# Gram reads and pair splits of a recommendation tower: the loop order of six access patterns

### What is the reference?

```python
e = jnp.stack([tbl_f[ids[:, f]] for f in range(27)], axis=1)      # 2048 x 27 x 128, float32
inter = jnp.einsum('bfd,bgd->bfg', e, e)                          # one 27 x 27 Gram matrix per sample
z = jnp.concatenate([e.reshape(2048, -1), inter[:, TRIU_I, TRIU_J]], axis=1)   # 3456 + 351
h = jnp.concatenate([z, dense_ctx], axis=1)                       # + 16
h = jnp.maximum(h @ W_top1 + b_top1, 0.0)                         # 512
h = jnp.maximum(h @ W_top2 + b_top2, 0.0)                         # 256
y = h @ W_top3                                                    # 1
```

### What was edited?

The four functions read and write the same elements; the order in which an instruction walks through them is another. A Gram read walked with the 27 features innermost: neighbours in PSUM, and 128 bytes apart in `d_feat`. It now walks with the four samples innermost: 1,024 bytes apart in PSUM, and neighbours in `d_feat`. A pair split walked with the 32 values of `t` innermost: neighbours in PSUM and 16 bytes apart in `th` and `tl`. It now walks with the four values of `j` innermost: 128 bytes apart in PSUM and neighbours in `th` and `tl`.

```diff
--- before.py
+++ after.py
@@ -431,8 +431,8 @@
                         act.wait_ge(pack_done, c)
                 for j in range(Q):
                     a = FP * j
-                    d = d_feat[a:a + FP, :, q * Q:(q + 1) * Q].rearrange("p g t -> p t g")
-                    nc.scalar.mul(d, gram[q % 2][a:a + FP, :, 0, a:a + NF], 0.5).then_inc(gram_half, 1)
+                    d = d_feat[a:a + FP, :, q * Q:(q + 1) * Q]
+                    nc.scalar.mul(d, gram[q % 2][a:a + FP, :, 0, a:a + NF].rearrange("p t g -> p g t"), 0.5).then_inc(gram_half, 1)
 
             def pack(c):
                 act.wait_ge(full_done, 2 * (c + 1))
@@ -444,8 +444,8 @@
             def pairs_high(c):
                 act.wait_ge(pair_turned, c + 1)
 
-                nc.scalar.copy(th[:, 0:KT, :].rearrange("p k (t j) -> p k j t", j=Q),
-                               misc_turn[:, 0:KT, :].rearrange("p k (j t) -> p k j t", j=Q)).then_inc(pair_high, 1)
+                nc.scalar.copy(th[:, 0:KT, :].rearrange("p k (t j) -> p k t j", j=Q),
+                               misc_turn[:, 0:KT, :].rearrange("p k (j t) -> p k t j", j=Q)).then_inc(pair_high, 1)
 
             def relu1(par, c):
                 act.wait_ge(acc_done, c + 1)
@@ -534,8 +534,8 @@
                 for j in range(Q):
                     a = FP * j
                     dve.wait_ge(gram_half, c * (QUADS * Q) + q * Q + j + 1)
-                    d = d_feat[a:a + FP, :, q * Q:(q + 1) * Q].rearrange("p g t -> p t g")
-                    ins = nc.vector.tensor_tensor(d, gram[q % 2][a:a + FP, :, 1, a:a + NF], d, ALU.add)
+                    d = d_feat[a:a + FP, :, q * Q:(q + 1) * Q]
+                    ins = nc.vector.tensor_tensor(d, gram[q % 2][a:a + FP, :, 1, a:a + NF].rearrange("p t g -> p g t"), d, ALU.add)
                 ins.then_inc(gram_read, 1)
 
             def fill_full(c):
@@ -552,9 +552,9 @@
 
             def pairs_low(c):
                 dve.wait_ge(pair_high, c + 1)
-                nc.vector.tensor_tensor(tl[:, 0:KT, :].rearrange("p k (t j) -> p k j t", j=Q),
-                                        misc_turn[:, 0:KT, :].rearrange("p k (j t) -> p k j t", j=Q),
-                                        th[:, 0:KT, :].rearrange("p k (t j) -> p k j t", j=Q).bitcast(F32),
+                nc.vector.tensor_tensor(tl[:, 0:KT, :].rearrange("p k (t j) -> p k t j", j=Q),
+                                        misc_turn[:, 0:KT, :].rearrange("p k (j t) -> p k t j", j=Q),
+                                        th[:, 0:KT, :].rearrange("p k (t j) -> p k t j", j=Q).bitcast(F32),
                                         ALU.subtract).then_inc(pair_low, 1)
 
             def h1_low(c):
```

### What did one profiled run look like?

The page is one execution under the profiler, slowest core; times in us unless marked ns, Lnnn a source line. Parts: engine busy times, 40 slices in busy tenths (PEclk is TensorE's granted clock), DMA queues, the critical chain, the costliest instruction groups (busy, mean ns, idle before and its releaser), DMA issues.

```text
span 584.3 us, 9652 instructions
## 1 busy us (share of the span) xinstructions
PE 528.2 (90%) x2689; PEld 485.9 (83%) x2689; DVE 373.0 (64%) x799; ACT 317.7 (54%) x745; POOL 415.5 (71%) x436
## 2 busy tenths in 40 slices
PE   2879899898999989899998989999898999989894
PEld 1768789797988979798897979989797998978773
DVE  6777647476574747657474765747476485748592
ACT  6986446274544627454462745446274454628371
POOL 6777777777777777777777777777777777777400
PEclk9999899999999999999999999999999899999998
DMA  7882122221222222121221212122221212212100
GB/s 221 263 244 70 52 51 56 52 55 51 56 53 51 54 51 54 50 55 51 53 53 51 54 50 55 51 53 54 51 54 50 55 50 55 54 51 56 32 2 1
DMA packets 24530, 37.60 MB, mean 64 GB/s; under 512 B 12864, under 2 KB 13776, under 8 KB 24512
## 3 DMA queue, kind: packets, MB, share of 16 engines
q0 software_dynamic: 13824, 28.34, 18.4%
q1 hardware_dynamic: 10688, 9.05, 5.4%
HBM read 37.35 MB, written 0.01 MB: 64 GB/s over the span
## 4 chain that ended last, share of the span: by engine, by line
PE 60%; DMA 14%; POOL 11%; issue 5%; DVE 5%; ACT 4%; POOLq 1%; SPq 0%; DVEq 0%
PE acc L256 13%; PE acc L257 11%; PE acc L258 11%; POOL rows L222 11%; DMA rows<-in_tbl_dram,idx 9%; PE gram L269 8%; PE x_turned_bank L241 6%; DMA arena<-in_w_dram 4%; DVE arena L538 3%; PE acc L288 2%; PE acc L289 2%; PE acc L292 2%; PE misc L299 1%; PE misc L314 1%; PE misc L310 1%
## 5 line engine op out<-in xcount | busy, mean ns | idle before, releaser
L222 POOL DMA_INDIRECT rows<-in_tbl_dram,idx x432 | 415.3, 961 | 133.6 <-issue 109.5
L435 ACT ACTIVATE arena<-gram 32x108 f32<-32x108 f32 x512 | 184.6, 361 | 51.0 <-PE gram L269 41.1
L256 PE MATMUL acc<-w_high,x_split 128*128 128x512 f32 x432 | 197.7, 458 | 1.8 <-DVE x_split L516 1.8
L538 DVE TENSOR_TENSOR arena<-gram,arena 32x108 f32<-32x108 f32 x512 | 186.5, 364 | 18.2 <-ACT arena L435 8.4
L257 PE MATMUL acc<-w_low,x_split 128*128 128x512 f32 x432 | 173.4, 401 | 0.0
L258 PE MATMUL acc<-w_high,x_split 128*128 128x512 f32 x432 | 172.7, 400 | 0.0
L256 PEld LDWEIGHTS acc<-w_high,x_split 128*128 128x128 f32 x432 | 132.4, 307 | 3.4 <-DVE x_split L516 2.4
L257 PEld LDWEIGHTS acc<-w_low,x_split 128*128 128x128 f32 x432 | 134.6, 312 | 0.2
L258 PEld LDWEIGHTS acc<-w_high,x_split 128*128 128x128 f32 x432 | 131.5, 304 | 0.4
L516 DVE TENSOR_TENSOR x_split<-x_turned_bank,x_split 128x512 fp32r<-128x512 f32 (+1 forms) x112 | 75.3, 672 | 84.5 <-ACT x_split L414 84.4
L241 PE MATMUL x_turned_bank<-ident,rows 128*128 128x128 f32 x432 | 81.4, 285 | 42.9 <-DMA rows<-in_tbl_dram,idx 39.5
(11 more groups left out here) (42 smaller groups left out, 276.6 us busy)
## 6 DMA issues: line engine op xcount, KB each, us to landing
arena<-in_w_dram SPq DMA_DIRECT2D x27, 256.0 KB, 3.7
rows<-in_tbl_dram,idx POOLq DMA_INDIRECT x432, 2.5
packed<-in_dense_ctx_dram SPq DMA_DIRECT2D x64, 2.0 KB
arena<-in_w_tail_dram SPq DMA_DIRECT2D x2, 256.0 KB, 3.7
arena<-in_W_top_dram SPq DMA_DIRECT2D x2, 256.0 KB, 4.0
idx<-in_ids_dram SPq DMA_DIRECT2D x16, 13.5 KB
arena<-in_w_tail_dram SPq DMA_DIRECT2D x1, 224.0 KB, 3.6
b<-in_b_top_dram SPq DMA_DIRECT2D x1, 128.0 KB, 4.0
```

Of the source, the lines that this page charges most:

```text
L222: nc.gpsimd.indirect_dma_start(rows[:, slot, :], None, t[f"tbl_{f}"], bass.IndirectOffsetOnAxis(ap=idx[par][:, f:f + 1], axis=0),).then_in ...
L256: nc.tensor.matmul(acc[par][:, :], xh, w1h[:, f, :], start=f == 0, stop=False)
L435: nc.scalar.mul(d, gram[q % 2][a:a + FP, :, 0, a:a + NF], 0.5).then_inc(gram_half, 1)
L538: ins = nc.vector.tensor_tensor(d, gram[q % 2][a:a + FP, :, 1, a:a + NF], d, ALU.add)
```

### What were the times without the change?

| | value |
|---|---|
| time, median of 3 | 585.77 us (584.12 to 586.19) |
| profiled execution: its own time, span | 586.11 us, 584.3 us |
| granted TensorE clock | 0.99 of full speed |
| TensorE matmul busy | 528.2 us (90%) |
| GpSimd busy | 415.5 us (71%) |
| VectorE busy | 373.0 us (64%) |
| ScalarE busy | 317.7 us (54%) |

### Did it help?

The kernel now needs 0.78% less time.

The changed kernel takes 582.28 us (median of 20 runs, 579.33 to 584.11); the kernel before, run beside it, takes 586.5 us (20 runs, 584.12 to 589.51). The ratio is 0.9922, 95% interval 0.9907 to 0.9936: 0.78% faster, or 586.5 x 0.0078 = 4.6 us, interval 3.8 to 5.5 us.

What follows compares the result with a forecast made beforehand. The prediction took TensorE and the gathers feeding it to bound the steady chunks, with only the end gaining: 2.4, 2.5 and about 0.35 us, summed as 5.2, from 585.8 to about 580.6 us; it predicted 580.7 us, range 577.0 to 584.3.

Steps and rivals of the forecast that it cites:

- nothing in the steady chunks: Between 80 and 520 us TensorE waits 22.4 us, all for gathered rows, so the shortened work there counts zero.
- what stepping costs: Gram reads, 108 elements: a stepped SBUF write costs about 95 ns on ScalarE, 75 on VectorE; stepping in PSUM costs nothing.
- the first term: Last chunk, Gram reads of chunk 14 on VectorE: 32 adds x 0.075 us save 2.4 us, under TensorE's longest wait, 2.7.
- the second term: Gram reads of chunk 15 on the chain: some 12 ScalarE reads x 0.095 and 18 VectorE adds x 0.075 save 2.5 us.
- the last pair split: At the end: saves about 0.35 us on ScalarE; VectorE's half is hidden behind the high products.
- the strongest way to the other side: Small adds' inputs, stepped between runs of four, cost about 100 ns per instruction: end 6 us longer, 592 us; slower 0.05.

### Why was the prediction right?

The main cause of the measured 4.6 us is that the Gram reads in the last chunk's part got shorter (361 to 251 ns on ScalarE, 364 to 265 ns on VectorE), where VectorE and ScalarE, and not TensorE, set the pace. With the new access order in that part alone the kernel ran at 0.9887 of the time before (interval 0.9836 to 0.9939); with it everywhere else, and the old order in that part, at 1.0003 (0.9979 to 1.0027); with the Gram reads alone changed in all chunks, at 0.9927 (0.9898 to 0.9955).

The terms are read from four stretches of the last chunk's part: from the turning of h1 at its start to the block transpose (L546) behind the Gram reads of chunk 14, from there to TensorE's first product of chunk 14's pair rows (L288), from there to the block transpose behind the Gram reads of chunk 15, and from there to the end.

**Right: nothing in the steady chunks.** The forecast put zero there, because TensorE waited for nothing but gathered rows. ScalarE's 62 us and VectorE's 55 us of saved busy time are real and turned into idle time. TensorE's waits for rows between 80 and 520 us are 22.4 us before and 23.0 us after.

**Right: what stepping costs, and where.** The forecast took 0.9 and 0.7 ns per element for a stepped write and nothing for a stepped read of PSUM, from forms that the kernel already had, and got 95 and 75 ns for 108 elements. For the pair splits it estimated about 495 and 565 ns in the new order; they measured 478 and 556 ns. Measured behind the end of the kernel, where nothing else runs, a Gram read whose write steps by 16 bytes takes 348 - 249 = 99 ns more on ScalarE and 334 - 257 = 77 ns more on VectorE than one that writes in a row. The Trainium skill, "Advanced Engine Details and Errata", section "Memory Cachelines", says that SBUF has cachelines of 16 bytes and that at least two hits on one are needed to absorb the access latency. The table of forms agrees: 8 bytes apart, two float32 values to a line, costs 1 to 6 ns, 16 bytes apart costs 77 to 99 ns, and the steps of 32 and 128 bytes cost between 8 ns less and 5 ns more than that. By the same section PSUM has lines of 8 bytes, and patterns that are not contiguous slow down matmuls. No run here shows it for matmuls; for reads by ScalarE and VectorE 1,024 bytes apart the measured cost is 0 ns.

**Mis-sized: the price inside the kernel.** There the reads got 110 and 99 ns shorter (361 to 251, 364 to 265), not 95 and 75. The new form runs in the kernel nearly as it does alone (251 against 249, 265 against 257 ns); the old one runs 21 and 28 ns slower in the kernel than alone (361 against 340, 364 against 336). It is not the gathers: after the last of them the old form still took 357 and 363 ns on average. Whether another engine slows it, or the reads measured alone were faster because they used the first 32 partitions only and took VectorE's second input from another tile, was not tried.

**Mis-sized: the first term, 2.4 us for chunk 14's reads.** It counted 32 adds at 75 ns, under a cap of TensorE's longest wait, 2.7 us. The stretch got 16.53 - 14.69 = 1.84 us shorter, though 32 adds at 99 ns would be 3.2 us. The longest wait was the wrong one: 2.7 us stood before chunk 15's pair transposes, and 1.9 us before chunk 14's, of which 1.0 us is left. After the change VectorE is no longer the pacer of this stretch. These are the shares by line of the chain in it, before (525.7 to 542.3 us) and after (525 to 539.7 us):

```profile
by line: DVE arena L538 67.4%; DVE x_split L516 12.5%; DVE arena L546 6.6%; DVE turned_low L562 4.2%; issue 3.8%; ACT turned_high L456 3.6%; PE misc L299 2.7%; DVE arena L568 2.6%; DVE arena L571 2.6%; PE acc L258 1.4%; DVEq L545 0.3%
```

```profile
by line: PE gram L269 23.4%; PE acc L256 16.3%; PE acc L257 11.3%; PE acc L258 11.1%; PE x_turned_bank L241 9.0%; DVE arena L546 7.4%; DVE arena L538 6.0%; DVE x_split L516 4.7%; ACT x_split L414 4.0%; PE misc L314 3.3%; PE misc L310 3.2%; 
```

TensorE's busy time in it agrees, all of 14.70 us in the changed kernel (upper line; window, its length, then busy us of TensorE matmul and load, VectorE, ScalarE and GpSimd) and 15.93 of 16.50 before (lower line):

```profile
525.00:539.70 14.70, 14.70 (x90) 14.15 (x89) 11.70 (x40) 9.96 (x36) 11.04 (x13) 1.00 0.19 55
```

```profile
525.70:542.20 16.50, 15.93 (x96) 14.80 (x94) 14.81 (x39) 13.41 (x36) 12.31 (x13) 1.00 0.20 53
```

When the 32 adds for chunk 14 were cut further, from 265 to 169 ns, by leaving out most of their features, the stretch gave only 0.5 us more, about what the four adds behind its last feature split give (4 x 0.096 = 0.4 us).

**Not in the forecast: the gathers.** The next stretch, to the first product of chunk 14's pair rows, got 6.57 - 6.21 = 0.36 us longer. Ahead of that product TensorE turns rows of the last chunk, and the saved time brings it there hardly later than the rows are: TensorE had no wait for rows in this stretch before, and in the changed kernel its weight loads waited 0.5 us for them. Where the Gram reads alone were changed, TensorE waited 0.9 us for these rows, and the stretch took 549.32 - 541.9 = 7.4 us. So of the 1.84 us of the first stretch 1.48 us are left here.

**Right within 0.3 us, by a wrong count: the second term, 2.5 us for chunk 15's reads.** The third stretch took 19.50 us before, and 19.5 us in the two other kernels that keep the old order for chunk 15's reads; with the new one it took 16.67 us, in the changed kernel and in the kernels with the new order in the last part alone or for the Gram reads alone. That is 2.83 us. The forecast counted 12 ScalarE reads and 18 VectorE adds on the chain. Its own row, 12.5% and 14.7% of the 44.3 us from 540 us on, gives 15 reads and 18 adds, and four of these adds belong to chunk 14, which the first term has already. On the old chain from 554 to 568 us stood 41.1% of ScalarE's reads and 36.2% of VectorE's adds, that is 5.75 / 0.361 = 16 and 5.07 / 0.364 = 14 of them. At the forecast's prices that is 2.6 us, so the two slips of the count cancelled by luck; at the measured savings it is 16 x 0.110 + 14 x 0.099 = 3.1 us. Again TensorE's order came onto the chain (38.0% of it are Gram matmuls from 551.5 to 563 us).

**Right: the last pair split, 0.35 us.** It went from 0.84 to 0.49 us on the chain.

The terms measured are 1.48 + 2.83 + 0.35 = 4.66 us against a forecast of 5.2, and 4.6 us by the runs; that they meet within 0.1 us, closer than the interval of the runs, is luck. The forecast of 580.7 us is 1.6 us under the measured 582.28: 0.6 us from the terms, 0.7 us because the kernel before is at 586.5 us over 20 runs where the forecast started from the 585.8 us of three, and the rest is rounding and scatter.

**It did not happen: the strongest way to the other side.** The forecast feared that VectorE's inputs would pay for the step between runs of four. An add with runs of four, 128 bytes from run to run, takes 257 ns, as one with everything in a row. The old order was the one that paid, on its second input too (318 against 257 ns when only that one steps). The 6 us of this rival also counted the ScalarE reads, which have no second input; its 50 adds at 100 ns are 5 us.

**Why the profiled execution gained 2.8 us only.** Its last stretch, from the block transpose of chunk 15 to the end, took 18.57 us against 16.35 us before, which hides 2.2 us. TensorE's granted clock fell there to 0.50, its 1.2 GHz level, after TensorE had been idle for 1.98 and 0.57 us while VectorE and ScalarE finish the pairs, and stayed there to the end. In the kernel before, with idle times of 2.73 and 0.92 us, it fell too, and came back: from 578 to 580 us it was at 1.00 again.

```profile
573.00:578.00 5.00, 3.79 (x10) 2.75 (x11) 0.86 (x1) 1.06 (x2) 0.00 (x0) 0.66 0.00 0
```

In the kernel that has the new order in the last part alone the same instructions, after the same idle times, kept the full clock and took 577.8 - 563.04 = 14.8 us. So 3.8 us lie between the two outcomes for one and the same end. The kernel with the old order in the last part had its clock at 0.50 there too, from 574 us to the end, and its last stretch was 18.9 us, so the fall isn't tied to the change. The Trainium skill, "TensorE: Matmul & The Clock Gate", section "What's actually happening", says that the default is the throttled state and that activity releases it, and its table has the levels of 1.2 and 2.4 GHz. The windows agree with the levels, and no run here shows what decided between the two outcomes.

**The gain is not the clock's.** The mean granted clock of a whole execution is on record for every execution of the changed kernel, of the experiments and of the kernel before run beside them. Leaving out the kernels run once, it was 0.996 or more in 10 of 30 executions with the new order in the last part, and in none of 25 with the old order there, so a clock that holds more often may give a share of the difference between medians; how large a share was not measured. But among executions on the same chip with a mean of 0.985 or less, the five with the new order in the last part took 583.4 to 584.0 us, and the eight with the old order there 588.3 to 591.6 us. The gain is there at the low clock too.

### What carries over to other kernels?

Where an instruction moves a transposed block between PSUM and SBUF, let the loop run so that the float32 values on the SBUF side, write and second input, are neighbours, and leave the steps to the PSUM side: here that took 110 ns off a 361 ns read. Then ask who waits: 15 steps of 16 gave nothing for it, and the 0.8% came from the last part, where little is left to overlap. And a saving on such a stretch ends where the next engine takes over. Count it against that engine's waits in the same stretch, not against its longest wait, and against what keeps its own pace: here the gathered rows took back a part of what the adds had saved.

### What did the runs show of the hardware?

- A stepped second input in SBUF costs a VectorE add 61 ns on 108 elements (318 against 257), a stepped write 69 ns (326), both together 79 ns (336): they overlap and don't add.
- The step of 16 bytes costs at least as much as the one of 128 (348 and 340 ns on ScalarE, 334 and 326 ns on VectorE), the step of 8 bytes almost nothing (255 and 258 ns against 249 and 257).
- The stepped form took 21 to 28 ns more inside the kernel than alone behind its end, the form in runs of four 2 to 8 ns more; what makes the difference was not tried.
- The same end of the kernel took 14.8 us with the granted clock at 1.00 and 18.6 us with it at 0.50, with the same instructions and the same idle times of TensorE ahead of them (1.98 and 0.57 us). What decided between the two was not shown.
